# Edge stage of a graph layer: reciprocal roots by Newton's iteration on VectorE, a ring of 16 gathered chunks, weight products placed between the first sums

## What was changed

The root of the variance moves from GpSimd to VectorE: a first guess from the bits of the float, then three rounds of Newton's iteration of three operations each, on four chunks at once, with the parts of a round spread over the step. Gather index, keys, scatter index and needed fills are copied for four chunks at once. The ring of gathered chunks has 16 places instead of 8, a loop turn 16 steps instead of 8, and the pipeline is 14 steps deep instead of 10. The weight products on TensorE and `part_centre` on VectorE, which stood ahead of the steps, stand between them, and the wait for a product's place moves from VectorE to ScalarE.

```diff
-            need = sb("need", [1, 8], I32, stack=stage)
-            g_idx = sb("g_idx", [P, 8], I32, stack=stage)
-            s_idx = sb("s_idx", [P, 8], I32, stack=stage)
-            key = sb("key", [P, 8, 2], stack=stage)
-            xg = sb("xg", [P, 8, D], stack=stage)
-            e_bn = sb("e_bn", [P, 8, 6], stack=stage)
-            e_mv = sb("e_mv", [P, 8, 2], stack=stage)
-            e_var = sb("e_var", [P, 8], stack=stage)
-            e_rstd = sb("e_rstd", [P, 8], stack=stage)
+            need = sb("need", [1, 16], I32, stack=stage)
+            g_idx = sb("g_idx", [P, 16], I32, stack=stage)
+            s_idx = sb("s_idx", [P, 16], I32, stack=stage)
+            key = sb("key", [P, 16, 2], stack=stage)
+            xg = sb("xg", [P, 16, D], stack=stage)
+            e_bn = sb("e_bn", [P, 16, 6], stack=stage)
+            e_mv = sb("e_mv", [P, 16, 2], stack=stage)
+            e_half = sb("e_half", [P, 16], stack=stage)
+            e_rstd = sb("e_rstd", [P, 16], stack=stage)
+            e_term = sb("e_term", [P, 16], stack=stage)
...
-            e_eps = sem("edge_var_eps")
-            e_pow = sem("edge_rstd")
+            newton = sem("edge_root_steps")
...
-            U = 8
+            U = 16
...
-            STATS_LAG, POW_LAG, SCALE_LAG = 3, 4, 6
-            SPREAD_LAG, MASK_LAG, SUM_LAG, MEAN_LAG, TURN_LAG, PRODUCT_LAG, SCATTER_LAG = 4, 5, 7, 8, 9, 10, 10
-            LAG_A = 10
+            STATS_LAG, SPREAD_LAG, MASK_LAG, SCALE_LAG, SUM_LAG = 3, 8, 9, 10, 11
+            MEAN_LAG, TARGET_LAG, TURN_LAG, PRODUCT_LAG, SCATTER_LAG = 12, 12, 13, 14, 14
+            LAG_A = 14
+            ROUNDS = 3
+            ROOT_STEPS = 2 + 3 * ROUNDS
+            ROOT_GUESS = float(0x5f3759df - (1 << 22) - (1 << 30))
...
+                        at_least(act, scattered_rows[r], (turn * 2 + (j - PRODUCT_LAG) // 8) * 16)
...
                 def gather(j):
-                    pool.indirect_dma_start(xg[:, j % 8, :], None, x,
-                                            bass.IndirectOffsetOnAxis(ap=g_idx[:, j % 8:j % 8 + 1], axis=0)
-                                            ).then_inc(gathered[j % 8], 16)
+                    pool.indirect_dma_start(xg[:, j % 16, :], None, x,
+                                            bass.IndirectOffsetOnAxis(ap=g_idx[:, j % 16:j % 16 + 1], axis=0)
+                                            ).then_inc(gathered[j % 16 // 2], 16)
...
+                        at_least(pool, xe_ready, n - 15)
                         pool.wait_ge(indexed, n + 1)
                         gate(pool)
                         gather(j - 1)
                         gather(j)
-                    n = turn * U + j - POW_LAG - 1
-                    if inside(n, CHUNKS):
-                        r = (j - POW_LAG - 1) % 8
-                        pool.wait_ge(e_eps, n + 2)
-                        pool.tensor_tensor(e_rstd[:, r:r + 2], e_var[:, r:r + 2], minus_half[:, 0:2],
-                                           ALU.pow).then_inc(e_pow, 1)
...
-                v.tensor_copy(g_idx[:, :], src_i[:, 0:8]).then_inc(indexed, 8)
+                v.tensor_copy(g_idx[:, :], src_i[:, 0:16]).then_inc(indexed, 16)
...
                 def edge_step(turn, j):
                     n = turn * U + j
-                    if inside(n, CHUNKS):
-                        if not isinstance(n, int) or n >= 8:
-                            at_least(v, gathered[j], turn * 16)
+                    if inside(n, CHUNKS) and j % 4 == 0:
+                        size = min(4, CHUNKS - n) if isinstance(n, int) else 4
+                        if not isinstance(n, int) or n >= 16:
+                            v.wait_ge(gathered[j // 2], turn * 32)
+                            v.wait_ge(gathered[j // 2 + 1], turn * 32)
                             gate(v)
-                            v.tensor_copy(g_idx[:, j:j + 1], src_i[:, bass.ds(n, 1)]).then_inc(indexed, 1)
-                        v.tensor_copy(key[:, j, :], keys[:, bass.ds(n, 1), :].rearrange("p a b -> p (a b)")).then_inc(keyed, 1)
+                            v.tensor_copy(g_idx[:, j:j + size], src_i[:, bass.ds(n, size)]).then_inc(indexed, size)
+                        v.tensor_copy(key[:, j:j + size, :], keys[:, bass.ds(n, size), :]).then_inc(keyed, size)
...
+                    root_round(turn, j, 0)
...
+                    root_round(turn, j, 1)
...
-                        v.wait_ge(e_aggr, n + 1)
-                        v.tensor_scalar(e_var[:, r:r + 1], e_mv[:, r, 1:2], LN_EPS, None, ALU.add).then_inc(e_eps, 1)
+                    root_round(turn, j, 2)
+                    n = turn * U + j - TARGET_LAG
+                    if inside(n, CHUNKS) and (j - TARGET_LAG) % 4 == 0:
+                        r = (j - TARGET_LAG) % 16
+                        size = min(4, CHUNKS - n) if isinstance(n, int) else 4
+                        for i in range(r, r + size):
+                            at_least(v, scattered_rows[i % 8], (turn * 2 + (j - TARGET_LAG) // 8 - 1) * 16)
+                        gate(v)
+                        v.tensor_copy(need[:, r:r + size], need_i[:, bass.ds(n, size)])
+                        v.tensor_copy(s_idx[:, r:r + size], tgt_i[:, bass.ds(n, size)]).then_inc(targeted, size)
+                    root_start(turn, j)
...
-                        v.wait_ge(e_pow, turn * 4 + (j - SCALE_LAG) // 2 + 1)
+                        v.wait_ge(newton, (turn * 4 + (j - SCALE_LAG) // 4) * ROOT_STEPS + ROOT_STEPS)
...
+                def quad_at(turn, j, lag):
+
+                    first = turn * U + j - lag
+                    if (j - lag) % 4 or not inside(first, CHUNKS):
+                        return None
+                    size = min(4, CHUNKS - first) if isinstance(first, int) else 4
+                    slot = (j - lag) % 16
+                    return slice(slot, slot + size), (turn * 4 + (j - lag) // 4) * ROOT_STEPS, first + size
+
+                def root_start(turn, j):
+                    at = quad_at(turn, j, STATS_LAG + 3)
+                    if at:
+                        four, base, last = at
+                        v.wait_ge(e_aggr, last)
                         gate(v)
-                        v.tensor_copy(need[:, r:r + 1], need_i[:, bass.ds(n, 1)])
-                        v.tensor_copy(s_idx[:, r:r + 1], tgt_i[:, bass.ds(n, 1)]).then_inc(targeted, 1)
-
+                        v.tensor_scalar(e_half[:, four], e_mv[:, four, 1], LN_EPS, -0.5, ALU.add,
+                                        ALU.mult).then_inc(newton, 1)
+                        v.wait_ge(newton, base + 1)
+                        v.tensor_scalar(e_rstd[:, four].bitcast(I32), e_half[:, four].bitcast(I32), -0.5, ROOT_GUESS,
+                                        ALU.mult, ALU.add).then_inc(newton, 1)
+
+                def root_round(turn, j, part):
+                    for i in range(ROUNDS):
+                        at = quad_at(turn, j, STATS_LAG + 4 + i)
+                        if at:
+                            four, base, last = at
+                            v.wait_ge(newton, base + 2 + 3 * i + part)
+                            if part == 0:
+                                v.tensor_tensor(e_term[:, four], e_half[:, four], e_rstd[:, four],
+                                                ALU.mult).then_inc(newton, 1)
+                            elif part == 1:
+                                v.tensor_tensor(e_term[:, four], e_term[:, four], e_rstd[:, four],
+                                                ALU.mult).then_inc(newton, 1)
+                            else:
+                                v.scalar_tensor_tensor(e_rstd[:, four], e_term[:, four], 1.5, e_rstd[:, four],
+                                                       ALU.add, ALU.mult).then_inc(newton, 1)
...
-                part_centre()
-                run_steps(v, CHUNKS, LAG_A, U, 2, edge_step, {2: part_targets, 4: part_bias, 6: part_scale,
-                                                              10: part_high, 12: part_low, 15: part_fx})
+                run_steps(v, CHUNKS, LAG_A, U, 2, edge_step, {2: part_targets, 3: part_centre, 5: part_bias,
+                                                              12: part_scale, 16: part_high, 19: part_low,
+                                                              22: part_fx})
...
-                pe.wait_ge(ones_set, 2)
-                pe.wait_ge(columns_read, 1)
-                for k in range(KC):
-                    pe.matmul(bank[6][:, 0:D], ones_f[:, :], w1[:, k, :], start=(k == 0), stop=(k == KC - 1))
-                pe.wait_ge(wx_copied, 4)
-                pe.wait_ge(small, 5 * 16)
-                pe.wait_ge(wx_centred, 1)
-                for h in range(HEADS):
-                    cols = slice(h * SLICES, (h + 1) * SLICES)
-                    pe.matmul(bank[4][:, cols], wxC[:, h, 0:P], ws[:, :], start=True, stop=True)
```

(82 more changed lines are left out.)

## The program it belongs to

```python
xn = layernorm(x)                                  # x: 50000 x 256, float32
neigh_sum = segment_sum(xn[src], dst, 50000)       # 12500 edges, sorted by dst
deg = segment_sum(ones(12500), dst, 50000)
h = concatenate([xn, neigh_sum / maximum(deg, 1)[:, None]], -1)
out = relu(h @ W + b)
x = x + out / maximum(norm(out), 1e-12)
x = x + slice_attention(layernorm(x))              # 8 heads, 64 slices
```

## Baseline

| | us |
|---|---|
| median of 3 runs (lowest, highest) | 2674.48 (2673.99, 2678.35) |
| the profiled execution | 2675.1, its span 2673.3 |
| busy over the span: PE, DVE, ACT, POOL | 2552.8, 2330.9, 1866.0, 1911.4 |
| last scatter of the edge stage starts | 328.34 |
| from 200 to 250: PE, DVE, ACT, POOL busy | 40.07, 29.67, 24.09, 40.33 of 50.00 |
| from 250 to 300: PE, DVE, ACT, POOL busy | 41.45, 32.01, 24.59, 40.56 of 50.00 |
| longest waits from 200 to 300 | DVE `xe` for POOL `e_rstd` 35.5 (17 times); ACT `product` for DVE `s_idx` 32.8 (16 times) |

### One profiled run, no edit

One profiled execution on the slowest core, in us unless ns is written; L12 is line 12 of the kernel. 1 busy time (PEld: TensorE's weight loads), 2 busy tenths in 40 slices (PEclk: granted clock), 3 DMA queues, 4 the chain that ended last, 5 costly groups with the idle time before them and its releaser, 6 DMA issues. The chain is left out here.

```text
span 2673.3 us, 55042 instructions
## 1 busy us (share of the span) xinstructions
PE 2552.8 (95%) x14793; PEld 2191.0 (82%) x14793; DVE 2330.9 (87%) x4861; ACT 1866.0 (70%) x3638; POOL 1911.4 (72%) x1651
## 2 busy tenths in 40 slices
PE   6888769999999999999999999999999899999999
PEld 5666658888888888888888888888887688888888
DVE  5666479999999999999999999999998488888888
ACT  2444468888888888888888888888887233333332
POOL 4888659999999999999999999999999100000000
PEclk8999989999999999999999999999999899999999
DMA  7994234344343343343443443433432599999996
GB/s 252 344 354 152 73 127 158 143 157 151 140 156 152 146 157 144 146 157 144 154 155 141 151 155 143 157 149 141 157 145 96 225 366 375 374 375 375 378 372 258
DMA packets 152302, 541.14 MB, mean 202 GB/s; under 512 B 18527, under 2 KB 20011, under 8 KB 152254
## 3 DMA queue, kind: packets, MB, share of 16 engines
q1 hardware_dynamic: 141388, 515.48, 50.7%
q0 software_dynamic: 9408, 24.25, 3.0%
q10 hardware_dynamic: 1458, 0.84, 0.1%
HBM read 272.39 MB, written 269.57 MB: 203 GB/s over the span
## 5 line engine op out<-in xcount | busy, mean ns | idle before, releaser
L1278 PE MATMUL banks<-MLH,wTH 128*128 128x512 f32 x1568 | 550.5, 394 | 2.4 <-DVE MLH L1333 2.4
L884 POOL TENSOR_TENSOR wL<-w,wH 128x1024 fp32r<-128x1024 f32 x196 | 471.3, 2405 | 2.8 <-ACT wH L1022 2.7
L1370 ACT ACTIVATE wTH<-wTg 128x2048 fp32r<-128x2048 f32 x98 | 187.7, 1916 | 367.7 <-PE banks L1279 367.7
L1279 PE MATMUL banks<-MLH,wTL 128*128 128x256 f32 x1568 | 438.2, 279 | 0.0
L899 POOL TENSOR_TENSOR w<-e,erec 128x1024 f32<-128x1024 f32 x196 | 374.6, 1911 | 0.3 <-DVE erec L979 0.3
L1278 PEld LDWEIGHTS banks<-MLH,wTH 128*128 128x128 f32 x1568 | 294.5, 188 | 73.1 <-DVE MLH L1333 2.9
L1072 PE MATMUL banks<-CL,yTH 128*128 128x512 f32 x784 | 325.1, 415 | 4.1 <-DVE yTL L984 4.0
L1090 PE MATMUL banks<-wL,yH 128*128 128x512 f32 (+1 forms) x784 | 326.2, 416 | 2.7 <-POOL wL L884 2.7
L1092 PE MATMUL banks<-wH,yL 128*128 128x512 f32 (+1 forms) x784 | 312.0, 398 | 0.0
L1094 PE MATMUL banks<-wH,yH 128*128 128x512 f32 (+1 forms) x784 | 309.5, 395 | 0.0
L1073 PE MATMUL banks<-CH,yTL 128*128 128x512 f32 x784 | 309.1, 394 | 0.0
(11 more groups left out here) (212 smaller groups left out, 6920.7 us busy)
## 6 DMA issues: line engine op xcount, KB each, us to landing
wT_s<-wT SPq DMA_DIRECT2D x196, 512.0 KB, 3.1
wTg<-wT_s SPq DMA_DIRECT2D x98, 1024.0 KB, 7.2
nbr<-fill SPq DMA_DIRECT2D x98, 512.0 KB
ns<-nbr SPq DMA_DIRECT2D x98, 512.0 KB, 4.9
x_s<-x SPq DMA_DIRECT2D x98, 512.0 KB, 2.7
x1g<-x_s SPq DMA_DIRECT2D x98, 512.0 KB, 8.9
xs<-in_x SPq DMA_DIRECT2D x97, 512.0 KB, 3.8
out_x<-res SPq DMA_DIRECT2D x97, 512.0 KB, 5.8
```

The source lines that it names most:

```text
L884: pool.tensor_tensor(wL[:, r2, :], w[:, r2, :], wH[:, r2, :].bitcast(F32), ALU.subtract).then_inc(wL_ready, 1)
L1278: pe.matmul(to[:, :], wTH[:, r, at], MLH[:, k, :], start=(k == 0), stop=False)
L1279: last = pe.matmul(to[:, D:2 * D], wTL[:, r, at], MLH[:, k, D:2 * D], start=False, stop=(k == HC - 1))
```

## On the chip

The kernel now needs 0.58% more time.

The changed kernel takes 2690.07 us (median of 4 runs, 2688.26 to 2692.05); the kernel before took 2674.53 us beside it. The ratio is 1.0058, with a 95% interval of 1.0045 to 1.0070: slower by 15.5 us, where 33.5 us less was forecast. The profiled execution took 2688.26 us, the fastest of the four; its span is 2686.4 us.

The account below looks back on a forecast made before the run. GpSimd was taken to bound the edge stage: first scatter 50 us, first scatter pair 2.65 us, 40 pairs at 5.24 us, then the longer tail, ending near 296 instead of 329.3 us; 2674.5 - 33.5 = 2641 us, range 2631 to 2654 us.

Parts of the forecast that it names:

- GpSimd has no slack: Edge stage: GpSimd sets the pace; its gathers, scatters, gaps and roots fill the 5.88 us of a pair of chunks.
- 5.24 us a pair: GpSimd, edge stage, without roots: 2 x 0.99 + 2 x 1.03 + 1.2 us, 0.64 us less for each pair of chunks.
- the first scatter: Start of the edge stage's scatters on GpSimd: estimated at 50 us, where it was at 53.73 us before.
- TensorE's 2.3 us a step: Edge stage: TensorE needs about 2.29 us a chunk when unheld, 4.58 us a pair, so GpSimd stays the limit.
- The tail: Last pair of gathers to last scatter's end: 24.3 us before; four steps deeper at 2.29 us give back 9.2 us.
- A slower VectorE: Edge stage: waits between Newton's steps make a chunk 3.1 us, not 2.94 us; 16 us, 2690 us; slower overall: chance 0.03.
- The forecast's sum for GpSimd's pair before: GpSimd before: two gathers, two scatters, four gaps of about 0.30 us, roots 0.75 us, gap 0.19 us, given as 5.9 us.

## Looking back

### Why the prediction was wrong

**The main cause.** The forecast said that GpSimd has no slack, so that 0.64 us taken from it for each pair of chunks is 0.64 us gained: 5.24 us a pair. It left out whether the chunks' results would be there in time for the faster scatters. A pair took 6.26 us. GpSimd was the limit only as long as the results came back in time for its scatters. The way from a gather's issue through its landing, VectorE, and ScalarE to the release of a scatter was too short by about one microsecond in the changed kernel, and GpSimd then waited for products: 46.4 us between 59 and 310 us, where it had no such wait over 0.3 us before. With each scatter issued one pair of gathers later, and nothing else changed, the kernel took 2654.9 us instead of 2690.1 us. That is 35.2 us of the 49 us between the forecast (2641 us) and the measured time. The 49 us are made up of 40.6 us of pace (40 pairs, 1.02 us each), 6.5 us by which the first scatter came later than its estimate, and about 2 us by which the median lies above the profiled execution.

**What made the way too short.** The number of steps between a gather and the scatter that depends on its landing was not changed; the time that they offer and the time that they need were. The 0.64 us that left each pair were part of the offered time; that share was not measured by itself. The two gathers of a pair now share one semaphore, so the first chunk's statistics wait for the second gather, issued 1.3 us later. With a semaphore for each gather the kernel took 2669.2 us, 20.9 us less. And the gathers land later while the 98 fills of 512 KB run, a median of 4.4 us after their issue against 2.8 us after the fills. In the kernel before it was much the same (4.1 us and 2.7 us), so this does not tell the two kernels apart; it fits with the short waits' coming while the fills run. At 91.06 us a gather was issued, and the scatter behind it went out 8.0 us later, where GpSimd alone would have been there after 7.0 us. With a landing 1.6 us sooner it is 6.4 us, worked out from these numbers, and from 225 to 310 us, after the fills, GpSimd in fact waited for products only once over 0.3 us, after a loop turn. That the fills cause the later landing is read from the times alone; no kernel without fills was run. The root's steps on VectorE stand in the same way: from the start of the statistics to that of the reciprocal it is 0.90 us at 95.77 us, with two of them between, and 0.75 us at 97.17 us, with none. No run took them out.

**The second cause, not seen at all.** The forecast took a longer loop body as free. VectorE's loop has 16 steps instead of 8 in a turn, and at each of its three turns back the engine stood 2.8 to 4.0 us at the head and 1.5 to 2.7 us a few instructions later with nothing to wait for; GpSimd's waits of 7.7, 7.4 and 6.4 us follow them. With VectorE's steps written out the stalls were gone and the kernel took 2674.6 us, 15.5 us less. That shows the loop as the cause of the stalls. That its length is what matters is read from the kernel before, whose turns of 8 steps never stood over 0.6 us; the changed pipeline was not run with 8 steps. The expectation for this run was 20 to 25 us less; the short waits grew from 24.9 to 32.2 us where the long ones had been. The packets of one instruction queue went from 28 (before) to 47 (changed) and to 37 with the steps written out. The Trainium skill, in "Runtime: NRT & Kernel Launch", section "Instruction fetch mechanics", says that an engine holds only two blocks of its instructions at a time and that a taken branch to a place outside them waits for a fetch by DMA. The stalls at the turns would fit that, but the profile names no fetch, and no run shows that the loop's head lay outside the two blocks. So the mechanism is inferred, while the stalls and their end are measured. The same section calls the crossing of a block's boundary mostly hidden; if the second stall, after the branch, is such a crossing, it was not hidden here, at 1.5 to 2.7 us.

**Both together.** With the scatters one pair of gathers later and VectorE's steps written out the kernel took 2644.6 us, inside the forecast range of 2631 to 2654 us, and GpSimd ran at 5.22 us a pair. The two repairs are worth 35.2 and 15.5 us alone and 45.5 us together, 5.2 us less than their sum: an extra pair in flight also swallows part of each loop stall, as GpSimd's longest wait of 2.8 us instead of 7.7 us shows where it was the only repair. With both repaired, no loss of pace is left.

**The clock.** A wait of TensorE can cost more than its length. After 1.89 us of idleness the granted clock was 0.57 from 98 to 102 us and a step took 4.0 us instead of 2.3 us; after a loop stall, with TensorE idle for 5.89 us, it was 0.50 for 5 us. It did not fall each time: after 2.41 us of idleness, up to 146.78 us, it stayed at 1.00 for the next four microseconds. Over 60 to 130 us the mean clock was 0.94 in the changed kernel, 1.00 before and 1.00 with both repairs. The Trainium skill's page "TensorE: Matmul & The Clock Gate" says in the section "Part 1: The HAM clock gate" that the array gets half the clock after it was idle; the trace agrees with that after the loop stall, at 0.50. How much of the 46.4 us this adds was not separated.

**What was right.** A pair of chunks costs GpSimd 5.24 us without the root: 5.22 us measured where nothing held it. TensorE's 2.3 us a step holds. The tail, from the last pair of gathers to the end of the last scatter, was to grow by 9.2 us because the pipeline is deeper, and it grew by 9.0 us. Newton's steps did not put VectorE on the path by their work: its busy time from 200 to 310 us fell from 66.8 to 61.1 us while it took the statistics of 37 chunks in both, and with both repairs GpSimd kept the forecast pace with these steps in place. A slower VectorE was the strongest rival in the forecast, with 2690 us, and its time was met by another mechanism, so the match is luck.

**What was mis-sized.** The forecast's sum for GpSimd's pair before does not come out as written: two gathers, two scatters, four gaps of 0.30 us, the root of 0.75 us and its gap of 0.19 us make 6.18 us. The timeline has three gaps of 0.30 us and one of 0.19 us, behind the root, which makes 5.88 us:

```profile
254.43 0.76 POOL L441 TENSOR_TENSOR e_rstd<-e_var,minus_half 128x2 f32<-128x2 f32 x1
255.37 1.05 POOL L424 DMA_INDIRECT nbr<-product,s_idx  x1 [0.18 <-issue]
```

The 0.64 us to be saved stand. The first scatter was put at 50 us and came at 56.5 us. The last of the weight products stand between the first and the second sum, so the second sum starts at 44.84 us instead of 42.55 us, and VectorE stood 2.1 us for them and then spent about 2 us on their scaling before it went on with its chunks. This is read from the timeline; no run put the weight products back. The shared semaphore has a part in it: with one for each gather the first scatter came at 54.45 us.

### What to carry to other kernels

An engine without idle time is only the limit at its present pace. Before time is taken off it, follow what it waits for through every engine that works in order, with the landing time of the transfers, and see how much slack remains; here 1.9 us less of it in each pair (0.64 us of pace and 1.3 us of a shared semaphore, an estimate from the two parts), together with the loop's stalls, cost more than the whole gain. One more item in flight is the cheap test, and a longer loop body is not free: look at the head of each turn for idle time that has no releaser.

### What was not expected of the hardware

VectorE stood idle for 2.8 to 4.0 us at the head of each repeated loop turn of 16 steps and for 1.5 to 2.7 us shortly after; with 8 steps it never stood over 0.6 us at a head. And the length of one idle time did not tell whether TensorE's clock would fall: in the changed kernel it fell after one of 1.89 us (0.57 from 98 to 102 us) and stayed at 1.00 after one of 2.41 us. The end of that idle time, then the window from there:

```profile
146.78 0.67 PE L713 MATMUL banks<-xe,equal 128*128 128x258 f32 x2 [2.41 <-DVE xe L596]
146.78:150.78 4.00, 4.00 (x23) 3.63 (x24) 1.61 (x8) 2.25 (x7) 1.39 (x2) 1.00 0.97 352
```
